# Semaphores cleared by ranges between two stages, and the wait for the last weight stores moved

### What does this kernel compute?

```python
x = x + quantised_experts(layernorm(x), fside, ctx)        # int8-style linears
x = x + ffn(layernorm(x), lut, gate_idx, up_idx, down_idx) # weights w = lut[idx]
x = x + mamba_scan(ctx, layernorm(x), ...)                 # conv, dt, state scan over 512 steps
x = x + mixture_of_experts(layernorm(x), ...)              # 32 experts, top 8

def _ghost_linear(x, idx, lut):
    w = lut[idx]
    return jnp.einsum('bsh,oh->bso', x, w)
```

### What does the change do?

`start_up` sorts the numbers of the semaphores, joins neighbouring numbers to ranges, and issues one clear for each range. The increments by `START` stay, one for each of the 16 semaphores of `sems`. The two semaphores `w_out` are made outside of both blocks and are no longer among those that `start_up` clears. The front block no longer waits for them at its end; the loads of `W` in the second block do, up to the eleventh chunk.

```diff
 def start_up(nc, sems, from_zero=()):
 
+    numbers = sorted(x.num for x in [*sems, *from_zero])
+    runs = []
+    for n in numbers:
+        if runs and runs[-1][1] == n:
+            runs[-1][1] = n + 1
+        else:
+            runs.append([n, n + 1])
     with nc.Block() as block:
         @block.sync
         def _(sp):
-            for x in from_zero:
-                sp.sem_clear(x)
+            for first, end in runs:
+                sp.sem_clear(range(first, end))
             for x in sems:
-                sp.sem_clear(x)
                 sp.sem_inc(x, START)
...
-        w_out = [sem(f"w_out{q}") for q in range(2)]
...
-            for q in range(2):
-                sp.wait_ge(w_out[q], 32 * (WHALVES // 2))
             sp.wait_ge(bc_out, 16 * NB)
...
             def load_up(j):
+                if j < CH:
+                    for q in range(2):
+                        sp.wait_ge(w_out[q], 32 * (j + 1))
                 if j >= UPBUF:
                     sp.wait_ge(gu_ready, 2 * (j - UPBUF) + 2)
...
             def load_down(j):
+                if j < CH:
+                    for q in range(2):
+                        sp.wait_ge(w_out[q], 32 * (j + 1))
                 if j >= DNBUF:
                     sp.wait_ge(half_done, 2 * (j - DNBUF) + 2)
...
         filled = whole.enter_context(nc.semaphore("rows_filled"))
-        front_block(nc, d, s, filled)
-        mix_and_experts_block(nc, d, s, out, filled)
+        w_out = [whole.enter_context(nc.semaphore(f"w_out{q}")) for q in range(2)]
+        front_block(nc, d, s, filled, w_out)
+        mix_and_experts_block(nc, d, s, out, filled, w_out)
```

More of the change, by code:

```diff
@@ L144, in batch_at, with front_block @@
     return b if o == 0 and 0 <= b < NB else -1
-def front_block(nc, d, s, filled):
+def front_block(nc, d, s, filled, w_out):
     with ExitStack() as ctx:
@@ L956, in downs_of_slot, with mix_and_experts_block @@
     return early + halves_of_slot(g - 2)
-def mix_and_experts_block(nc, d, s, out, filled):
+def mix_and_experts_block(nc, d, s, out, filled, w_out):
     ALL = NB * UNITS
```

### What does the profiler show before the change?

One profiled execution on the slowest core, in us unless ns is written; L12 is line 12 of the kernel. 1 busy time (PEld: TensorE's weight loads), 2 busy tenths in 40 slices (PEclk: granted clock), 3 DMA queues, 4 the chain that ended last, 5 costly groups with the idle time before them and its releaser, 6 DMA issues. The chain is left out here.

```text
span 1894.3 us, 26370 instructions
## 1 busy us (share of the span) xinstructions
PE 1535.1 (81%) x9320; PEld 1312.2 (69%) x9328; DVE 1313.4 (69%) x1918; ACT 910.7 (48%) x1579; POOL 791.7 (42%) x477
## 2 busy tenths in 40 slices
PE   5857778676528986996898799648899999999896
PEld 3445355444427986895897689637779899998785
DVE  6677597776559989999998999624445555555452
ACT  3444546445224445344444534414456666666563
POOL 1010000010045456445654643357735666762555
PEclk9879788897758997997998799858999999999998
DMA  7988799985572582375359236459998999999876
GB/s 210 344 282 273 280 323 369 332 266 176 165 311 77 191 345 76 124 278 223 106 190 372 73 119 236 165 189 342 388 365 235 253 260 259 256 261 220 228 168 78
DMA packets 187942, 445.47 MB, mean 235 GB/s; under 512 B 41616, under 2 KB 43664, under 8 KB 177568
## 3 DMA queue, kind: packets, MB, share of 16 engines
q1 hardware_dynamic: 115040, 283.37, 44.3%
q0 software_dynamic: 31760, 74.48, 16.8%
q10 hardware_dynamic: 41008, 85.89, 12.5%
HBM read 246.77 MB, written 205.28 MB: 239 GB/s over the span
## 5 line engine op out<-in xcount | busy, mean ns | idle before, releaser
L1429 POOL TENSOR_TENSOR mix_st<-mix_Bb,mix_du 128x2048 f32<-128x2048 f32 x64 | 293.4, 4584 | 267.9 <-DVE mix_st L2149 255.1
L2141 DVE TENSOR_TENSOR_SCAN mix_st<-mix_YY,mix_st 128x512 f32<-128x512 f32 x256 | 311.8, 1218 | 53.7 <-POOL mix_st L1429 32.2
L1847 ACT ACTIVATE mix_YY<-mix_dt,mix_A 128x512 f32<-128x512 f32 x256 | 176.9, 691 | 277.6 <-DVE mix_st L2141 273.6
L1473 POOL DMA_INDIRECT out_x<-moe_ys,moe_meta x130 | 209.6, 1613 | 192.4 <-ACT moe_ys L1973 93.5
L1594 PE MATMUL mix_G<-mix_xThi,mix_wup 128*128 128x256 f32 x1408 | 272.4, 290 | 15.2 <-issue 14.5
L1594 PEld LDWEIGHTS mix_G<-mix_xThi,mix_wup 128*128 128x128 f32 x1408 | 231.3, 199 | 18.1 <-issue 16.7
L1755 PE MATMUL mix_Dp<-moe_xhi,moe_whi 128*128 128x288 f32 x768 | 233.2, 304 | 1.1 <-DVE moe_wlo L2245 1.1
L1755 PE MATMUL mix_Dp<-moe_xhi,moe_wlo 128*128 128x288 f32 x768 | 227.5, 296 | 0.0
L1755 PE MATMUL mix_Dp<-moe_xlo,moe_whi 128*128 128x288 f32 x768 | 227.4, 296 | 0.0
L1620 PE MATMUL mix_YY<-mix_ident,mix_st 128*128 128x128 f32 x1024 | 145.2, 297 | 95.4 <-DVE mix_st L2149 95.2
L2255 DVE TENSOR_TENSOR moe_xlo<-mix_G,moe_xhi 128x512 fp32r<-128x512 f32 (+1 forms) x160 | 102.0, 638 | 163.1 <-ACT moe_xhi L1936 160.4
(11 more groups left out here) (216 smaller groups left out, 3059.5 us busy)
## 6 DMA issues: line engine op xcount, KB each, us to landing
x_by_expert<-front_zeros ACTq DMA_DIRECT2D x16, 4480.0 KB, 23.9
mix_wup<-w_halves SPq DMA_DIRECT2D x44, 1024.0 KB, 5.6
moe_raw<-in_ew SPq DMA_DIRECT2D x32, 1280.0 KB, 8.4
moe_xt<-x_by_expert SPq DMA_DIRECT2D x128, 256.0 KB, 8.4
mix_wdn<-w_halves SPq DMA_DIRECT2D x44, 512.0 KB, 6.5
front_idx<-in_idx SPq DMA_DIRECT2D x44, 384.0 KB, 9.1
w_halves<-front_wst SPq DMA_DIRECT2D x44, 384.0 KB, 7.8
mix_Bb<-bc_rows SPq DMA_DIRECT2D x16, 1024.0 KB, 9.9
```

What stands on the lines that cost most here:

```text
L1429: nc.gpsimd.tensor_tensor(st[:, g % STBUF, :, :], Bb[:, q, :, :], du[:, k % 2, :].unsqueeze(1).to_broadcast([P, NG, S]), ALU.mult).then_in ...
L1473: pool.indirect_dma_start(out=out_rows, out_offset=bass.IndirectOffsetOnAxis(ap=meta[0:rows, e % MBUF, j, 0:1].bitcast(U32), axis=0), in_= ...
L1847: nc.scalar.activation(dA, dt[:, k % 2, :], ACT.Exp, scale=A[:, c, m:m + 1]).then_inc(da_ready, 1)
L2141: nc.vector.tensor_tensor_scan(r, dA, r, 0.0, ALU.mult, ALU.add).then_inc(scanned, 1)
```

### How fast was the old version?

| | before |
|---|---|
| time, median of 3 runs (lowest to highest) | 1895.86 us (1895.57 to 1897.36) |
| span of the profiled execution | 1894.3 us |
| PE busy | 1535.1 us (81%) |
| DVE busy | 1313.4 us (69%) |
| ACT busy | 910.7 us (48%) |
| POOL busy | 791.7 us (42%) |

### What was expected?

The seam was taken as pure serial time set by SyncE's queue: 9.6 us less 0.4 to 1.0 saves about 8.9, with 0 for the moved wait and added waits. 1895.9 - 8.9 = 1887.0 us, range 1885.3 to 1890.0.

### Faster or slower?

| | before | after |
|---|---|---|
| median (lowest to highest), 12 runs each, taken together | 1896.19 us (1891.29 to 1902.49) | 1889.09 us (1883.04 to 1891.02) |
| profiled execution: its own time | not kept | 1889.96 us |
| profiled execution: span | 1894.3 us | 1888.2 us |

What follows compares the result with a forecast made beforehand.

Steps and rivals of the forecast that it cites:

- That seam time is serial: Between front stage and scan, about 516 to 527 us, engines have nothing to do; whatever leaves SyncE's queue shifts later stages forward.
- The price of a clear: In SyncE's queue at the seam: one single clear per 60 ns, though each lasts 30 ns; 9.6 us up to the drain.
- way to no gain: At the seam, a range clear walks semaphores at 60 ns, 9.2 us for 154; time 1895.5 or 1896.5; within 0.2%: 0.06.
- The price of a range: In SyncE's clearing at the seam: a range clear costs about what a single one does, a few take 0.1 to 0.3 us.
- the term that was mis-sized: The 16 increments that stay in SyncE's queue at the seam: 0.2 us, or up to 0.9 us at a clear's pace.
- The moved wait: End of front block: weight stores land by 513.4 us, x_store at 516.0 is still waited for; removing the w_out wait gives 0.
- 44 added waits: Two for each of 22 loads, satisfied on arrival, perhaps 0.05 us each; SyncE runs ahead in the scan, so 0.
- Time given back later: In the later stages, clock 0.89 and 0.93: time given back is possible if an earlier start shifts a grant; no size given.

### Why was the prediction right, and which term was mis-sized?

**The cause.** The kernel took 8.5 us less (ratio 0.9955, 0.9944 to 0.9967) because SyncE, alone at work between two barriers, issued one clear of 293 ns in place of 154 clears that came every 60 ns. With that part alone the kernel took 1887.15 us (0.9958); with only the stores' wait moved it took 1896.52 (1.0006, 0.9994 to 1.0017). The forecast was 1887.0 us from 1895.9, a gain of 8.9 us. The median came out at 1889.09 beside 1896.19 for the kernel before in the same set, 7.1 us apart. The times alone cannot tell 8.9 from 8.3 us; that the clearing gave 8.3 is read from the traces, and 8.0 of it are there at the first scan operation, 23.67 us after the last store's issue against 31.65.

**That seam time is serial.** The forecast said that nothing else runs between the blocks and that all later stages shift. It held in both directions. With each semaphore cleared twice, 9.2 us of clears were added, and the kernel took 9.5 us more (ratio 1.005, 1.0031 to 1.007). The scan lasted 642.4 us in the trace before, 642.3 after and 642.0 with the double clears: it neither gave time back nor took any.

**The price of a clear.** It was read from the starts of the records (138 in 8.3 us, 60 ns each) and not from their lengths (30 ns), and 154 more of them did take 9.2 us. The Trainium skill's "Perfetto Trace Analysis", section "Sequencer-only Instruction (DRAIN, etc)", says that the profiler records only the execution of such an instruction, without its fetch, its wait and its semaphore update. This trace agrees: the starts lie twice as far apart as the records are long. Adding up record lengths would have priced 154 clears at 4.6 us, half of what they cost. The forecast's way to no gain, a range clear that takes 60 ns for each of its numbers, did not come: the one clear lasted 0.3 us and not 9.2. (Its two times for that case, 1895.5 and 1896.5, are 1.0 us apart; 44 waits at its own 0.05 us would be 2.2, and 22 of them 1.1.)

**The price of a range.** The forecast took it as that of a single clear or a few, 0.1 to 0.3 us for all. It was one clear of 293 ns. Eleven clears of 14 numbers lasted 46 ns each, so the length grows by 1.8 ns a number.

**The increments: the term that was mis-sized.** The sum gave them 0.2 us, or up to 0.9 at a clear's pace, since pairs of clear and increment came every 73 ns and the clear explained 60. With 0.1 to 0.3 us for the range clears that is 0.3 to 1.2 us left of 9.6; the sum wrote 0.4 to 1.0 and took the middle, 0.7. Left were 1.3. Without a clear beside each, increments are instructions of their own: 15 records, one per 60 ns, about 1.0 us from the end of the range clear to the drain at 518.3. The trace before had no record of an increment; their price there was no price for them standing alone. So the clearing stretch shrank from 9.6 to 1.3 us, by 8.3 and not 8.9. With the increments taken out of the gap, the next block began 0.9 us sooner after the last store's issue (8.90 against 9.80 us), so the barrier did not need that time.

**The moved wait: worth nothing, for the reason given.** The last weight stores land by 513.4 us and the store of x at 516.0, which the front block still waits for. With the weights' wait moved alone, the trace shows the same 6.2 us of waiting, for the store of x, and the next block's first instruction at 526.81 us (526.67 before). When the wait for the store of x was moved too, the weight wait was worth 2.0 us in the trace: 18.89 us from that store's issue to the first scan operation, against 20.91 with the weights still waited for. The forecast priced each of the 44 added waits at perhaps 0.05 us, for which it had no row, and their effect at nothing, since SyncE runs ahead of the scan. In the trace with the weights' wait moved alone, two waits ahead of a load take about 0.06 us (0.10 to 0.11 us between two issues against 0.04 to 0.05), and the scan stays at 642.0 us.

**Time given back later.** The forecast allowed for it, by a shifted clock. It did not show: from the first to the last scan operation PE's granted clock is 0.90 in both traces, and from there on 0.93 in both. What moves in the traces is the last stage, between 704.2 and 713.5 us over eleven profiles, without regard to the edit. The granted clock does not order it: it is 0.93 in the shortest and 0.94 in one of 713.3 us. What causes that spread was not tried and stays open; it is larger than the effect of the change, and it made the difference of the two single spans 6.1 us.

**A better version.** With the waits for both kinds of stores in the second block and the increments near its end, the kernel took 1882.81 us (ratio to the kernel before 0.9923, 0.9907 to 0.994). Of the 7.1 us by which its seam opens earlier than with the change (2.73 us after the store of x is issued against 9.80), 4.6 reach the scan's start (19.07 against 23.67); the first loads, issued while the stores still write, give the rest back. With only the two waits moved it took 1885.22 us (0.9916 to 0.9955), so what the late increments add is not shown.

### What carries over to other kernels?

Between two barriers, count the instructions of the one engine that works, price them by the distance of their starts and not by the length of their records, and give what remains after the edit a price as if it stood alone. When several waits stand at one barrier, moving any but the one that ends last gives nothing, and moving that one gives only the distance to the next; move them all for more, and look at what the first loads then meet. Where single spans scatter by more than the effect, compare the pieces of the traces between fixed instructions.

### What did the runs show of the hardware?

- One range clear of 154 semaphores lasts 293 ns and one of 14 lasts 46 ns (70 ns from start to start): 1.8 ns for each number more, beside single clears at 60 ns each from start to start.
- An increment had no record and added about 13 ns where it followed a single clear, but took 60 ns where increments stood in a row (16 records for 16 increments, 15 where the first stood behind a range clear).
- A load issued while earlier stores still wrote was slow to land even at 32 KB (3.3 and 4.2 us, against 1.7 to 1.8 otherwise), and the 2 KB load behind it held its issuing queue for 1.31 us and not 0.43.
